# One graph and node kernel: transfers, tiles and fills in another order, and the addition of x moved to GpSimd

## What was changed

In `prepare`, five tiles of x are loaded ahead of the edge vectors and the input weights; the payload is read by one DMA on POOL's queue instead of 16 on SP's, stored by one instead of 16, and the sums are cleared by one instead of eight, all on POOL's queue. The stores of the table go from POOL's queue to SP's, each behind a load. ScalarE squares the edge vectors after three tiles instead of before all, and takes the root of the lengths at turn 13 instead of 20. `FINISH_AT` and `TILES_AT` shift, and all 50 tiles are turned and projected before the last transposes. In `sum_edges` the first gather goes ahead of the third fetch. In `finish`, two chunks of x are loaded first instead of four, sixteen small weights go to POOL's queue, the fifth softplus block is done during the chunks, the first chunk is decoded before the rows of the second are added, and the addition of x onto the normalised rows goes from VectorE to POOL.

```diff
-PIECES, CLEARS = 16, 8
-FIRST_PIECE, FIRST_STORE = 6, 26
-        FINISH_AT = (4, 13, 26, 38, 51, 64, 75, 85, 92, 103)
-        TILES_AT = (16, 16, 20, 22, 25, 27, 30, 33, 36, 39, 41, 45, 47, 49, 49)
+        FINISH_AT = (5, 16, 29, 37, 50, 64, 74, 85, 95, 105)
+        TILES_AT = (16, 17, 21, 21, 25, 27, 30, 32, 35, 38, 41, 43, 46, 49, 50)
...
-                if stage == 6:
+                if stage == 5:
                     squares()
...
         def _(sp):
             sp.dma_start(src[:, :], a["src"]).then_inc(s_src, 16)
+            def load(i):
+                sp.dma_start(x_t[i % RING][:, :], a["x"][i * P:(i + 1) * P, :]).then_inc(s_x[i % RING], 16)
+            def store(i):
+                drained.wait(sp, i)
+                sp.dma_start(a["table"][i * P:(i + 1) * P, :], table_rows[i % ROWS][:, :]).then_inc(s_tab[i % ROWS], 16)
+            for i in range(5):
+                load(i)
             sp.dma_start(rvec[:, :, :], a["edge_attr_3"]).then_inc(s_edge, 16)
             sp.dma_start(rcut[:, :], a["edge_weight"]).then_inc(s_edge, 16)
             sp.dma_start(w_in_raw[:, 0, :], a["W_in2f_s"]).then_inc(s_w_in, 16)
             sp.dma_start(w_in_raw[:, 1, :], a["W_in2f_v"]).then_inc(s_w_in, 16)
-            for i in range(RING):
+            for i in range(5, RING):
                 load(i)
-                if i >= FIRST_PIECE:
-                    load_piece(i - FIRST_PIECE)
...
-            for i in range(RING, NT):
-                normed.wait(sp, i - RING)
-                load(i)
-                if i < FIRST_PIECE + PIECES:
-                    load_piece(i - FIRST_PIECE)
-                if i == FIRST_STORE:
-                    sp.wait_ge(s_unit, 3)
-                if FIRST_STORE <= i < FIRST_STORE + PIECES:
-                    store_piece(i - FIRST_STORE)
-            sp.wait_ge(s_pay_out, 16 * PIECES)
...
+            behind = RING + 2
+            for i in range(RING, NT + behind):
+                if i < NT:
+                    normed.wait(sp, i - RING)
+                    load(i)
+                if i >= behind:
+                    store(i - behind)
...
         def _(pool):
+            pool.dma_start(pay[:, :, :], a["edges"]).then_inc(s_pay, 16)
             pool.memset(zeros[:, :], 0.0).then_inc(s_zeros, 1)
-            for i in range(NT):
-                drained.wait(pool, i)
-                pool.dma_start(a["table"][i * P:(i + 1) * P, :], table_rows[i % ROWS][:, :]).then_inc(s_tab[i % ROWS], 16)
+            pool.wait_ge(s_unit, 3)
+            pool.dma_start(a["pay"].rearrange("(p j) r -> p j r", p=C), pay[:, :, :]).then_inc(s_pay_out, 16)
+            pool.wait_ge(s_pay_out, 16)
+            pool.wait_ge(s_zeros, 1)
+            pool.dma_start(keep["node_sums"][:, :, :].rearrange("p b n -> p (b n)").rearrange("p (a z) -> p a z", z=ZERO),
+                           zeros[:, :].unsqueeze(1).to_broadcast([C, 4 * NP // ZERO, ZERO])).then_inc(s_cleared, 16)
...
         def _(act):
-            act.wait_ge(s_edge, 32)
-            for n in range(3):
-                nc.scalar.activation(rsq[n], rvec[:, n, :], ACT.Square).then_inc(s_sq, 1)
...
+                if n == 3:
+                    act.wait_ge(s_edge, 32)
+                    for m in range(3):
+                        nc.scalar.activation(rsq[m], rvec[:, m, :], ACT.Square).then_inc(s_sq, 1)
-                if n == 20:
+                if n == 13:
                     act.wait_ge(s_rsq, 1)
                     nc.scalar.activation(rnorm[:, :], rsq[0], ACT.Sqrt).then_inc(s_rnorm, 1)
...
                 fetch(g0)
                 fetch(g0.later(1))
+                gather(g0)
                 fetch(g0.later(2))
-                gather(g0)
                 gather(g0.later(1))
...
-            for s in range(4):
+            for s in range(2):
                 sp.dma_start(x[:, s, :, :], rows_of[s]).then_inc(s_x[s], 16)
...
                 for dst, src in first:
                     sp.dma_start(dst, src).then_inc(s_w1, 16)
-                for dst, src in weights:
+                for dst, src in blocks:
                     sp.dma_start(dst, src).then_inc(s_w, 16)
+            for s in range(2, 4):
+                sp.dma_start(x[:, s, :, :], rows_of[s]).then_inc(s_x[s], 16)
...
         def _(pool):
             pool.iota(iota16_int[:, :], pattern=[[1, 16]], base=0, channel_multiplier=0).then_inc(s_iota, 1)
+            pool.wait_ge(s_zero, 1)
+                for dst, src in weights:
+                    pool.dma_start(dst, src).then_inc(s_w_few, 16)
+            def add_back(ch):
+                feats_done.wait(pool, ch.it)
+                pool.tensor_tensor(xl[:, ch.slot, :, :], xl[:, ch.slot, :, :], x[:, ch.slot, :, :], ALU.add).then_inc(added.sem, 1)
+            each(NCH, add_back)
...
-                nc.vector.tensor_tensor(xl[:, c, :, :], xl[:, c, :, :], x[:, c, :, :], ALU.add).then_inc(added.sem, 1)
...
+            sizes(0)
+            sizes(1)
...
+            add_logs(0)
+            dve.wait_ge(s_zero, 2)
+            sizes(2)
             add_rows(c0)
+            add_logs(1)
+            sizes(3)
+            split_first()
+            decode(c0)
+            add_logs(2)
             add_rows(c1)
-            decode(c0)
+            add_logs(3)
             def body(ch):
+                if soft_at(ch) is not None:
+                    sizes(soft_at(ch))
+                if soft_at(ch, 1) is not None:
+                    add_logs(soft_at(ch, 1))
                 if ch.later(1):
                     decode(ch.later(1))
```

More of the change, by code:

```diff
@@ L49 @@
 BATCH = 5
-PIECES, CLEARS = 16, 8
-FIRST_PIECE, FIRST_STORE = 6, 26
-assert TILES % PIECES == 0
 FREE = 1024
@@ L343, in place_units @@
             def place_units():
-                dve.wait_ge(s_pay, 16 * PIECES)
+                dve.wait_ge(s_pay, 16)
                 for i in range(3):
@@ L495, in _ @@
                 sp.dma_start(keep["wf1"][ROW * t + NRBF:ROW * t + NRBF + 1, t, :], a["bf1"]).then_inc(s_wf1, 16)
-            for i in range(RING, NT):
-                normed.wait(sp, i - RING)
-                load(i)
-                if i < FIRST_PIECE + PIECES:
-                    load_piece(i - FIRST_PIECE)
-                if i == FIRST_STORE:
-                    sp.wait_ge(s_unit, 3)
-                if FIRST_STORE <= i < FIRST_STORE + PIECES:
-                    store_piece(i - FIRST_STORE)
-            sp.wait_ge(s_pay_out, 16 * PIECES)
[L506 to L510, removed]
+            behind = RING + 2
[5 more added lines that the diff above has]
+                    store(i - behind)
             sp.wait_ge(s_wf1, 16 * 2 * TPG)
-            sp.wait_ge(s_cleared, 16 * CLEARS)
+            for s in range(ROWS):
+                sp.wait_ge(s_tab[s], 16 * (NT // ROWS + (s < NT % ROWS)))
         @block.gpsimd
@@ L522, in _ @@
                                pattern=[[-1, C]], channel_multiplier=1).then_inc(s_id, 1)
+            pool.dma_start(pay[:, :, :], a["edges"]).then_inc(s_pay, 16)
             pool.memset(zeros[:, :], 0.0).then_inc(s_zeros, 1)
-            for i in range(NT):
-                drained.wait(pool, i)
-                pool.dma_start(a["table"][i * P:(i + 1) * P, :], table_rows[i % ROWS][:, :]).then_inc(s_tab[i % ROWS], 16)
-            for s in range(ROWS):
-                pool.wait_ge(s_tab[s], 16 * (NT // ROWS + (s < NT % ROWS)))
+            pool.wait_ge(s_unit, 3)
[4 more added lines that the diff above has]
+                           zeros[:, :].unsqueeze(1).to_broadcast([C, 4 * NP // ZERO, ZERO])).then_inc(s_cleared, 16)
+            pool.wait_ge(s_cleared, 16)
         @block.scalar
@@ L597, in _ @@
                         root_of(n // BATCH)
-                if n == 20:
+                if n == 3:
+                    act.wait_ge(s_edge, 32)
+                    for m in range(3):
+                        nc.scalar.activation(rsq[m], rvec[:, m, :], ACT.Square).then_inc(s_sq, 1)
+                if n == 5:
+                    act.wait_ge(s_w_in, 32)
+                    nc.scalar.mul(w_in[:, :, :], w_in_raw[:, :, :], RC).then_inc(s_w_in, 1)
+                if n == 13:
                     act.wait_ge(s_rsq, 1)
@@ L657, in _ @@
                         project(i - 1)
+                if at < made == NT:
+                    project(NT - 1)
                 at = made
@@ L662, in _ @@
                              start=True, stop=True).then_inc(s_base, 1)
[L663 to L666, removed]
 def sum_edges(nc, a, keep):
@@ L1044 @@
 NF = 9
-N_FIRST, N_WEIGHTS = 20, 24
+N_FIRST, N_BLOCKS, N_FEW = 20, 8, 16
 PARTS = 3
@@ L1103, in finish @@
         s_w = sem("f_w")
+        s_w_few = sem("f_w_few")
         s_parts = sem("f_parts")
@@ L1140, in finish, with soft_at @@
         OUTS = 6
+        EARLY = 4
+        def soft_at(ch, later=0):
+            n = (ch.it - later + 4) // 5
+            return n if EARLY <= n < N // SOFT and ch.it - later == 5 * n - 4 else None
         def bank(ch, n):
```

(121 more changed lines are left out.)

2 lines of the change are left out of this document (removed).

## What the kernel has to compute

```python
def gnn(x, src, dst, edge_attr_20, edge_weight, edge_attr_3, W...):      # segments are src, gathered rows are dst
    xs = x[:, :C] @ (W_in2f_s / sqrt(C))                                 # the table: 6250 x 512, from normalised x
    xv = einsum('nci,cf->nfi', x[:, C:].reshape(n, C, 3), W_in2f_v) / sqrt(C)
    sj, vj = xs[dst], xv[dst]
    u = edge_attr_3 / norm(edge_attr_3)                                  # unit vectors
    h = softplus(edge_attr_20 @ Wf1 + bf1) - log 2
    W = (h @ Wf2 + bf2) * edge_weight
    agg = segment_sum(products of sj, vj, u with W, src)
    S = softplus(agg_s @ W1_s) - log 2;  V = agg_v @ W1_v
    return concat(S @ W2_s, V @ W2_v)

def ffn(x):                                                              # x already normalised
    four 16-wide argmaxes of x, two flags, masks from x[:, 0:3]
    y = two three-layer networks of width 160 (Wa, Ws) on these few features
    return x with one-hot results added in columns 128..160

x = x + gnn(layernorm(x), ...)
x = x + ffn(layernorm(x))
```

## Baseline

| | before |
|---|---|
| median of 3 runs | 2795.49 us (2794.48 to 2802.22) |
| profiled execution, its own time | 2786.84 us |
| its span in the trace | 2785.0 us |
| PE busy | 2524.0 us (91%) |
| DVE busy | 2111.2 us (76%) |
| ACT busy | 1462.1 us (53%) |
| POOL busy | 1586.9 us (57%) |
| `prepare`, until the edge stage starts | about 0 to 310 us |
| `finish`, from its first transfer | about 2432 to 2785 us |

### Its profile

The page is one execution under the profiler, slowest core; times in us unless marked ns, Lnnn a source line. Parts: engine busy times, 40 slices in busy tenths (PEclk is TensorE's granted clock), DMA queues, the critical chain, the costliest instruction groups (busy, mean ns, idle before and its releaser), DMA issues. The chain is left out here.

```text
span 2785.0 us, 54596 instructions
## 1 busy us (share of the span) xinstructions
PE 2524.0 (91%) x15779; PEld 2002.7 (72%) x15779; DVE 2111.2 (76%) x6600; ACT 1462.1 (53%) x3191; POOL 1586.9 (57%) x1629
## 2 busy tenths in 40 slices
PE   1466499999999999999999999999999999869998
PEld 1455278778778788777777777877877878746665
DVE  6677478777777778787778787877777777777775
ACT  5566255555555555555555555555555555433332
POOL 0011477777777777777777777777777777300000
PEclk9867699999999999999999999999999999979998
DMA  7577333343433333333334343334343433222221
GB/s 225 161 271 243 116 102 107 101 109 99 111 100 108 101 108 105 103 104 104 105 103 108 100 110 98 108 100 111 97 111 98 111 100 108 68 63 84 84 83 57
DMA packets 123197, 312.34 MB, mean 112 GB/s; under 512 B 29499, under 2 KB 43260, under 8 KB 123016
## 3 DMA queue, kind: packets, MB, share of 16 engines
q0 software_dynamic: 91808, 231.27, 30.5%
q1 hardware_dynamic: 30472, 79.53, 8.6%
q10 hardware_dynamic: 864, 0.92, 0.1%
HBM read 260.25 MB, written 38.45 MB: 107 GB/s over the span
## 5 line engine op out<-in xcount | busy, mean ns | idle before, releaser
L873 PEld LDWEIGHTS ps_sum<-hot,msg 128*128 128x128 f32 x7840 | 1061.1, 192 | 375.3 <-issue 346.4
L873 PE MATMUL ps_sum<-hot,msg 128*128 128x44 f32 (+1 forms) x7840 | 1123.1, 283 | 0.9 <-DVE msg L983 0.9
L734 POOL DMA_INDIRECT epay<-pay,ids x784 | 786.8, 1004 | 303.3 <-issue 187.4
L744 POOL DMA_INDIRECT got<-table,epay x784 | 770.3, 983 | 238.9 <-issue 236.1
L859 PE MATMUL ps_w<-wf,hT 128*128 128x512 f32 x1568 | 832.3, 613 | 0.0
L966 DVE SCALAR_TENSOR_TENSOR dot<-got,epay,dot 128x128 f32<-128x128 f32 x1568 | 449.6, 347 | 427.5 <-ACT dot L791 420.6
L798 ACT COPY ps_w<-bias 128x512 f32<-128x512 f32 x784 | 463.0, 591 | 287.5 <-DVE msg L983 274.3
L791 ACT ACTIVATE dot<-got,epay 128x128 f32<-128x128 f32 x784 | 250.4, 390 | 472.9 <-DMA got<-table,epay 429.1
L983 DVE TENSOR_TENSOR msg<-ps_w,got 128x384 f32<-128x384 f32 x784 | 425.3, 542 | 0.0
L981 DVE TENSOR_TENSOR msg<-ps_w,got 128x256 f32<-128x256 f32 x784 | 323.1, 412 | 6.7 <-PE ps_w L859 5.9
L859 PEld LDWEIGHTS ps_w<-wf,hT 128*128 128x128 f32 x1568 | 250.0, 194 | 7.8 <-issue 1.3
(11 more groups left out here) (176 smaller groups left out, 2545.5 us busy)
## 6 DMA issues: line engine op xcount, KB each, us to landing
node_sums<-zeros SPq DMA_DIRECT2D x8, 1573.5 KB, 25.6
node_sums<-in_edges SPq DMA_DIRECT2D x16, 784.0 KB, 9.4
pay<-node_sums SPq DMA_DIRECT2D x16, 784.0 KB, 8.3
epay<-pay,ids POOLq DMA_INDIRECT x784, 2.3
got<-table,epay POOLq DMA_INDIRECT x784, 3.6
x_t<-in_x SPq DMA_DIRECT2D x50, 250.0 KB
table<-table_rows POOLq DMA_DIRECT2D x50, 250.0 KB, 6.6
x<-in_x SPq DMA_DIRECT2D x25, 500.0 KB
```

The lines of the kernel that those rows point to most:

```text
L734: pool.indirect_dma_start(pay[gr.slot][:, t, :], None, a["pay"], bass.IndirectOffsetOnAxis(ap=ids4[gr.slot][:, t:t + 1], axis=0)).then_inc ...
L744: pool.indirect_dma_start(got[gr.slot][:, t, :, :].rearrange("p b c -> p (b c)"), None, a["table"], bass.IndirectOffsetOnAxis(ap=pay[gr.sl ...
L873: last = nc.tensor.matmul(acc[:, cols, :].rearrange("p b w -> p (b w)"), m[:, b, :], hots.rearrange("p b w -> p (b w)"), start=(t == 0 and ...
```

## Expected

It took VectorE's sort, waiting for late tile statistics, as the path before the edges, and TensorE as the limit after the node stage's start. 26 + 4 + 8 = 38 us off 2795 gave 2757 us, range 2718 to 2796 us.

## On the chip

New time over old: 1.011, so slower.

The changed kernel takes 2827.88 us (median of 3, 2826.2 to 2830.32) against 2795.49 us before: a ratio of 1.011, with a 95% interval of 1.0083 to 1.0137. It is slower by 32 us, where 38 us less had been forecast. The profiled execution spans 2824.5 us, 39.5 us more than before.

| stage | before, us | after, us | difference |
|---|---|---|---|
| `prepare`, to the first edge indices | 310.67 | 352.65 | +41.98 |
| `sum_edges` | 2121.97 | 2127.12 | +5.15 |
| `finish` | 352.36 | 344.73 | -7.63 |

A forecast was written before the change was run, and what follows sets the result against it.

The forecast's parts named there:

- half of VectorE's 53.6 us of waits, 26 us: First stage, before the edges: about half of both VectorE waits for square roots (53.6 us) goes, 26 us off.
- the strongest other side: First stage: bulk payload and clearing starve tile loads and table stores, root waits double; about 2820 us; slower, chance 0.13.
- The wait of 16.2 us for the root of the edge lengths: First stage: VectorE's 16.2 us behind the edge-length root, counted in the 53.6 us; ScalarE's root moves to turn 13.
- The 4 us at the start of the edges: Edge stage start: ScalarE waits 14.5 us for first gathered rows; gathering ahead of four fetches gives back about 4 us.
- The 8 us at the start of the node stage: Node stage start: weights landing (6.17 us) and TensorE's 6.94 us gap for features are on the chain; 8 us off.
- The addition on POOL: Node stage: handing it to POOL is off the path, gives nothing; TensorE busy 50.00 of 50.00 us, VectorE 38.74.

## Afterwards

### Why the prediction was wrong

**The main cause.** The change moved two kinds of traffic in the first stage, and each costs about half of what was lost there: the changed kernel took 2827.9 us, and 2787.7 us with the whole old first stage put back. First, the stores of the table left POOL's software queue for SyncE's hardware queue, which also loads the tiles. With bulk traffic cut into pieces but the stores left on SyncE, the kernel took 2808.5 us; with the stores back on POOL, and the pieces issued behind them, it took 2783.0 us (1.0032 and 0.9936 of the kernel before). Second, the payload read, the payload store and the clearing became three transfers of 12.8 to 12.9 MB, each started at once on POOL's queue. With these undone and the stores left where the change put them, the ratio fell from 1.0110 to 1.0032. In this order that is about 22 us for the bulk and 27 us for the stores; how the loss divides depends on the order in which the two are undone, and stores on POOL's queue beside whole bulk transfers were not tried.

**What makes the stores dear.** A tile is 125 rows of 2 KB. While only tiles were under way, loads and stores on SyncE's queue moved 127 GB/s and kept 0.33 of the 16 DMA engines busy; with the stores on ScalarE's queue it was 109 GB/s and 0.31, and the kernel was no faster (2833.5 us). Before the change, with stores on POOL's queue, such a stretch of 12 us had 140 GB/s and 0.44, in its best 4 us 168 GB/s and 0.57. Nor is the hardware queue narrow for all: before the change it carried the clearing, in pieces of 128 rows, at 0.79. A tile costs a load and a store of 256,000 B each, 512 KB in all: 4.0 us at 127 GB/s, and the changed kernel steps in 4.1 us there. ScalarE, when it is not held up, needs 3.2 us a tile. So after a hole the tiles can't catch up, and beside the paced pieces they stepped in 6.0 us. The Trainium skill, page "DMA: Bandwidth & Descriptors", section "Why a DMA increments its semaphore by 16 and not by 1", says that a transfer runs on the largest number of engines up to 16 that divides its outer dimension on both sides, on a hardware queue always the lowest-numbered ones, and that some copies on GpSimd's queue get all 16 though their rows don't divide. By this rule, as an estimate, 125 rows go over 5 of 16 engines, 0.31, and loads and stores over the same five. The shares of 0.33 and 0.31 agree, and so do the packets in the trace of the changed kernel: from 270 to 300 us five were in flight at once for 22 of the 30 us and never fewer than four, while beside the bulk read it was 16 for 27 of 28 us.

**What the bulk transfers do.** While the 12.8 MB read of the payload ran, the tiles' queue moved 0.13 MB in 28 us, and VectorE stood still for 45.3 us waiting for the first five tiles' square roots. The share follows from the packets: with the payload read and stored in rows of 2 KB the tiles' queue moved 2.12 MB in the same time. But that gained nothing (2836.6 us), because ScalarE takes the first root only after the edge vectors and the sixth tile, and it came to the sixth tile at 57.8 us instead of 57.7; nor did putting the read off until 38 us (2824.2 us), which cut the first hole to 14.8 us and opened another of 23.3 us, since the read then took 0.99 of the engines from 40 to 68 us. Pacing the payload store and the clearing by the tiles, the read left whole, did gain: 2806.2 us.

**Step by step.**

- The step that failed is the first: that half of VectorE's 53.6 us of waits, 26 us, would go. Instead the stage grew by 42.0 us: VectorE's waits for roots, of the variances and of the lengths, went from 53.6 to 60.0 us, and those behind the key transposes, which the sum left out, from 23.8 to 67.9 us. The sum took the order of the transfers as the cause of the waits and didn't ask how fast a tile's own load and store go on the queue that they were given. The trace of before had the number: the first loads alone ran at 124 GB/s, which is 2.1 us a load; with a store of the same size on the same queue that makes, as an estimate, 4.1 us a tile, where ScalarE needs 3.2. The prediction weighed sharing, halved the gain for it, and gave the loss as the strongest other side: tiles and table stores starved by bulk, about 2820 us. That side came about, with 2828 us, and it had a chance of 0.13. That its figure is so near is in part luck: the bulk is only half of the loss, and the price of moving the stores to SyncE's queue was in neither sum.
- The 26 us were also too much by themselves. With the bulk in pieces and the stores back on POOL's queue, and the sort's new steps and ScalarE's new order kept, the stage ended 6.7 us sooner than before the change (304.0 us against 310.7 us), and 47.9 us of waits for roots were left.
- The wait of 16.2 us for the root of the edge lengths went, as expected, but in the changed kernel it bought nothing, since VectorE waited for tiles elsewhere.
- The 4 us at the start of the edges, expected from gathering ahead of the third fetch, did not show. The first gathered rows are used 5 us sooner (the first message 23.5 us into the stage instead of 28.5), but the first window of sums is added 3.7 us later (61.3 us instead of 57.6), while TensorE's clock is granted at 0.67 instead of 1.00 for 15 us. With the gather behind the third fetch again, in one run, the first message was back at 28.6 us and the window came only 0.6 us sooner, so the order doesn't explain it, and the reason stays open.
- The 8 us at the start of the node stage were about right: the stage is 7.6 us shorter, and 5 to 8 us in all ten traces with the new node stage. Its start gained 11.9 us, and the fifth softplus block among the chunks gave some 5 us back (29.67 us for two chunks instead of 24.30).
- The addition on POOL gives nothing, as said: VectorE lost 5.4 us of work in each 50, TensorE stayed at 50.00 of 50.00, and two chunks took 24.30 us before and after. POOL takes 2.40 us for an addition that VectorE did in 1.22 us. What VectorE does beside it takes as long as before the change: the additions of rows onto x 412 ns on the mean, the statistics 685 ns. The normalisation never runs beside it.

### What to carry to other kernels

Before a transfer is moved to another queue, read how fast its shape goes there: here transfers of 125 rows were held to a third of the engines on the hardware queues and not on POOL's, a second hardware queue didn't help, and the first loads in the trace of before already showed it. A large transfer off the critical path took the engines from the small ones on it, so pace it by the consumer's progress, as a tile counter does, rather than start it as early as possible. And a wait that is shortened at one place is a gain only if the stream behind it can run faster than its consumer: compare the best step of the stream, here 4.1 us a tile, with that of the engine it feeds, 3.2 us.

### What the runs showed of the hardware that was not expected

- Transfers of 125 rows on the two hardware queues stayed at 109 to 127 GB/s and 0.31 to 0.33 of the DMA engines together, five packets at once for most of the time; with stores on POOL's queue it was 140 GB/s (0.44) over 12 us and 168 GB/s (0.57) in the best 4 us. Pieces of 128 rows on SyncE's queue had 0.79.
- In these traces two queues shared the engines by packets rather than by time: beside packets of about 50 KB (11.34 MB in 227) the tiles' queue got 1.2% of the engines' span, beside packets of about 4 KB (7.15 MB in 1804) 22.8%.
- POOL's addition of 125 x 1024 fp32 (2.40 us) did not lengthen what VectorE ran beside it, additions from PSUM onto rows of x (412 ns on the mean) and statistics (685 ns).
